# Second layer of a graph network: gathers that count on four semaphores in turn, each issued when the one four before it has landed

## The chip, the core and the metric

The kernel runs on one core of one Trainium2 chip. The metric is the device time of one execution in microseconds (us). A core has five engines that run their own instruction streams and meet at semaphores: TensorE (PE in the profile; PEld is its weight load), VectorE (DVE), ScalarE (ACT), GpSimd (POOL) and SyncE (SP), which here only issues DMAs. Each stream is read by the engine's sequencer, which waits on semaphores, does register arithmetic, issues DMAs and hands the rest to the engine.

## The reference

Four message-passing layers over 12,500 nodes of 32 features and 400,000 edges, each followed by a residual sum and a layer normalisation. The change touches the second, an equivariant convolution. Cut to what matters:

```python
src, dst = edge_index
R = relu(abs_distances[:, None] @ w1 + b1) @ w2 + b2   # radial network, 64 hidden, per edge
Y = spherical_harmonics(rel_vec)
Fj = features[src]                                     # gather of node rows, one per edge
for i, (mo, lo) in enumerate(RS):                      # RS = [(8, 0), (8, 1)]
    for j, (mi, li) in enumerate(RS):
        ...
        acc += NORM[i] * einsum('euv,ef,evi,ofi->euo', Rb[..., k], Yf, Fb, C)
out = zeros.at[dst].add(msg)                           # sum over the edges of a node
x = layernorm(x + out)
```

## The kernel before

Edges are padded and taken in G = 196 groups of 2048, a group as T = 16 columns of 128 edges (one edge a partition). In the second layer a loop handles four groups in each iteration; I call the work on one group a step. What each engine does in a step:

- **POOL** fetches the node rows `x[src]` of a group, `gathers(n)` (lines 1981 to 1994): 16 indirect DMAs, each of 128 rows of 32 floats from the table `d_tab` into one column of `xg[k]`, with k the group's parity. Before the first it waits for the group's indices (`li`, L1985) and for the buffer (`fxg`, L1987, given free by ACT's `spread`); before the ninth for `half` (L1991), which PE raises in the fourth part of a step. All 16 count on one semaphore, `g0` or `g1`, by 16 each. POOL waits for no landing before it issues the next one.
- **PE** computes the radial network's output for 2 columns at a time (`radial`, L2247, into the two buffers `pR`), sums early products (`pQ`, L2253), turns rows (`turned`, L2263) and moves messages to columns and back (`tp`, L2279 and L2290).
- **DVE** multiplies `pR` with the spread features (`products`, L2051 to L2062), sums (`sums`, L2071), prepares the next group in `head` (L2040, which waits for that group's gathers) and does `tail` and `scan`. `products` waits for `pR` (L2048); PE in turn waits until DVE has emptied a `pR` (L2241).
- **ACT** computes the hidden layer (L2160), spreads features (L2170 to L2175) and stores results.
- **SP** issues the step's loads: `e9` (L1954), four rows of `m` (L1147), `wrow` (L1948) and the indices (L1140).

Two groups of `xg` exist, so POOL may be up to two groups ahead of DVE. The first layer has an indirect DMA of another kind, which the change does not touch: `scatters` adds 128 rows to `d_acc`, 16 a group, on four semaphores `bank0` to `bank3` in turn, and there POOL does wait for the landing of the one four before (L1388 to L1394):

```python
i = t % BANKS
e.wait_ge(S(f"bank{i}"), it * 128 + (k * (T // BANKS) + t // BANKS + 1) * 16 ...)
...
e.indirect_dma_start(out=d_acc[i], ..., compute_op=ALU.add).then_inc(S(f"bank{i}"), 16)
```

The third layer's gathers (L2527) count on one semaphore a group and wait for no landing.

Of the kernel before, what the change touches and what calls it, by code (L numbers as in the profile page):

```python
# [23 lines left out]
G = 196  # L24
# [105 lines left out]
def bc(ap, axis, n):  # L130

    a = ap.unsqueeze(axis)
    shape = list(a.shape)
    shape[axis] = n
    return a.broadcast_to(shape)
# [16 lines left out]
def gnn_kernel(nc, a, out):  # L152
# [7 lines left out]
    def S(name):  # L160
        if name not in sems:
            keep = name.startswith(lasting)
            sems[name] = spare.pop() if spare and not keep else ctx.enter_context(nc.semaphore(f"{name}_{next(serial)}"))
        return sems[name]
# [6 lines left out]
    total = {}  # L171
# [8 lines left out]
    def sb(stack, name, shape, dt=F32):  # L180
        made[0] += 1
        return stack.enter_context(nc.sbuf_tensor(f"{name}_{made[0]}", shape, dt))
# [41 lines left out]
    with ctx:  # L224
# [42 lines left out]
        with ExitStack() as st, nc.Block() as block:  # L267
# [7 lines left out]
            @block.sync  # L275
            def _(e):
                e.dma_start(dA[:, :], a["dst_f"][1:EP + 1].rearrange("(p m) -> p m", p=P)).then_inc(S("ld"), 16)
                e.dma_start(dB[:, :], a["dst_f"][0:EP].rearrange("(p m) -> p m", p=P)).then_inc(S("ld"), 16)
                e.dma_start(d_srcf.rearrange("(p m) -> p m", p=P), a["src_f"].rearrange("(p m) -> p m", p=P)
                            ).then_inc(S("cp"), 16)  # L280
                e.dma_start(d_dstf[0:EP].rearrange("(p m) -> p m", p=P), a["dst_f"][0:EP].rearrange("(p m) -> p m", p=P)
                            ).then_inc(S("cp"), 16)
                e.dma_start(d_dstf[EP:EP + 1].rearrange("(a m) -> a m", a=1),
                            a["dst_f"][EP:EP + 1].rearrange("(a m) -> a m", a=1)).then_inc(S("cp"), 16)
                e.wait_ge(S("cp"), 48)
                e.sem_inc(S("cp"), -48)
# [417 lines left out]
        with ExitStack() as st:  # L704
            first = sb(st, "first", [1, NWIN])
# [154 lines left out]

        early.close()
        KR = -(-max(k for _, _, k in RUNS) // 2)
        PU = 4
        HEADS = ((0, 2), (2, 8), (8, WPC))
# [1021 lines left out]
        with ExitStack() as st:  # L1886
# [34 lines left out]
            with nc.Block() as block:  # L1921
# [53 lines left out]
                @block.gpsimd  # L1975
                def _(e):
                    for k in range(2):
                        e.sem_inc(S(f"fxg{k}"), 1)
                        e.sem_inc(S("half"), 1)

                    def gathers(n):

                        k = n % 2
                        e.wait_ge(S(f"li{n}"), 16)
                        e.sem_inc(S(f"li{n}"), -16)  # L1985
                        e.wait_ge(S(f"fxg{k}"), 1)
                        e.sem_inc(S(f"fxg{k}"), -1)  # L1987
                        for t in range(T):
                            if t == T // 2:
                                e.wait_ge(S("half"), 1)  # L1990
                                e.sem_inc(S("half"), -1)  # L1991
                            e.indirect_dma_start(out=xg[k][:, t, :], out_offset=None, in_=d_tab,  # L1992
                                                 in_offset=bass.IndirectOffsetOnAxis(ap=s_i[n][:, t:t + 1], axis=0)
                                                 ).then_inc(S(f"g{k}"), 16)

                    with e.Fori(0, G // 4) as it:
                        for n in range(4):
                            gathers(n)
                    for k in range(2):
                        e.wait_ge(S("half"), 1)  # L2000
                        e.sem_inc(S("half"), -1)
                        e.wait_ge(S(f"fxg{k}"), 1)
                        e.sem_inc(S(f"fxg{k}"), -1)
                        e.wait_ge(S(f"g{k}"), G // 2 * 256)
                        e.inc_swdge_sem([S(f"g{k}")], [G // 2 * 256], mode="sub")

                @block.vector
                def _(e):
# [22 lines left out]
                        e.sem_inc(S(f"fmg{k}"), 1)  # L2031

                    def head(n, count):
                        e.wait_ge(S(f"g{n % 2}"), count + total.get(f"g{n % 2}", 0))
                        e.sem_inc(S("past_" + e.engine.name), 1)
                        e.wait_ge(S(f"le{n}"), 16)
                        e.sem_inc(S(f"le{n}"), -16)
                        of = xg[n % 2][:, :, 8:32].rearrange("p t (v i) -> p t v i", i=3)
                        for i in range(3):
                            last = e.tensor_tensor(hp[:, i, :, :, :], bc(of[:, :, :, i], 1, 3), bc(e9[n][:, :, :, i], 3, 8),  # L2040
                                                   ALU.mult)
                        last.then_inc(S("hd"), 1)
# [54 lines left out]
                    def scan(n):  # L2097
                        scan_dve(e, b, n, tp[n % 2][:, :], ALU.mult, ALU.add)
                        e.sem_inc(S(f"fmg{n % 2}"), 1)

                    def step(n, count=0, first=False, last=False):
                        k = n % 2

                        e.wait_ge(S("hf"), 1)
                        e.sem_inc(S("hf"), -1)
                        if not first:
                            e.wait_ge(S("qc"), 1)
                            e.sem_inc(S("qc"), -1)
                        for u in range(8):
                            if u > 4:  # L2110
                                e.wait_ge(S("vq"), 1)
                                e.sem_inc(S("vq"), -1)
                            products(k, u)
                            if not first:
                                if u == 0:
                                    sums(1 - k, 7)
                                if u in (1, 2, 3):
                                    tail((n + 3) % 4, u - 1)
                                if u == 6:
                                    scan((n + 3) % 4)  # L2120
                            if u == 2 and not last:
                                head((n + 1) % 4, count)
                            if u > 2:
                                sums(k, u - 1)

                    head(0, 256)
                    step(0, 256, first=True)
                    with e.Fori(0, G // 4 - 1) as it:
                        for n in range(4):
                            step((n + 1) % 4, it * 512 + ((n + 2) // 2 + 1) * 256)  # L2130
                    step(1, G // 2 * 256)
                    step(2, G // 2 * 256)
                    step(3, last=True)
                    sums(1, 7)
                    e.wait_ge(S("qc"), 1)
# [1483 lines left out]
```

## Time and profile before

| | |
|---|---|
| three runs, us | 21,079.26, 21,099.42, 21,148.51 (median 21,099.42) |
| span of the profiled execution, us | 21,051.3; the median run lies 48.1 above it |
| granted TensorE clock over the span, share of 2.4 GHz | 0.730 |
| busy over the span | PE 13,080.7 us, DVE 11,189.2, POOL 11,766.6, ACT 3,072.5 |
| gathers of the second layer | 3136, from 6,679.4 to 12,457.9 us |

The span runs from the first to the last instruction of one execution; the profiled execution's time beyond that span is not listed apart, so the median run stands in for it. Busy times are of engines, not of their sequencers: waiting, register work and DMA issue count as idle. The second layer's edge loop is the stretch between about 6,680 and 12,520 us, 28% of the span; the tables that follow take their rows from 7,000 to 12,000 us, inside that loop.

### The profile page before, as it was taken

How to read it: one execution, taken by the hardware profiler on the slowest of the kernel's cores; microseconds unless marked ns; L12 is line 12 of the kernel's file. 1: busy time of each engine (PE TensorE's matmuls, PEld its weight loads, DVE VectorE, ACT ScalarE, POOL GpSimd, SP SyncE). 2: the span in 40 equal slices, each digit the busy share in tenths (PEclk: the TensorE clock that was granted, in tenths of full speed). 3: DMA queues.
4: the chain of work that ended last, by engine and by line, in shares of the span. 5: the costliest groups of instructions: out<-in, count | busy, mean ns of one | idle time of the engine just before them, and what ended most of it. 6: DMA issues, size and time to landing. Idle time of an engine off the chain costs nothing. (4 is left out here: it accounts for less than half of the span.)

```text
span 21051.3 us, 290806 instructions
## 1 busy us (share of the span) xinstructions
PE 13080.7 (62%) x92471; PEld 7364.9 (35%) x92471; DVE 11189.2 (53%) x19689; ACT 3072.5 (15%) x5120; POOL 11766.6 (56%) x10055
## 2 busy tenths in 40 slices
PE   0565555555554677676766653555555555699999
PEld 0344333333333444444444431211122112355554
DVE  2565544444443777777777763322223222567777
ACT  0222222222221111111111110111111111000000
POOL 4788888888886555555555554666666665100000
PEclk6565555555556888888888876666666666799999
DMA  7344444444444222222222212333333333478887
GB/s 276 47 39 37 37 38 39 36 38 37 37 38 47 46 48 48 47 49 47 48 47 47 48 38 36 72 70 72 72 70 72 70 71 68 125 255 293 291 292 267
DMA packets 3778478, 1817.18 MB, mean 86 GB/s; under 512 B 2956641, under 2 KB 3551914, under 8 KB 3758858
## 3 DMA queue, kind: packets, MB, share of 16 engines
q1 hardware_dynamic: 1777244, 1336.91, 22.9%
q0 software_dynamic: 669312, 166.80, 10.3%
q10 hardware_dynamic: 1330864, 300.38, 7.8%
q8 instruction: 539, 8.83, 0.2%
q14 instruction: 519, 4.25, 0.1%
HBM read 1474.43 MB, written 392.90 MB: 89 GB/s over the span
## 5 line engine op out<-in xcount | busy, mean ns | idle before, releaser
L1992 POOL DMA_INDIRECT xg<-d_tab,s_i x3136 | 3217.7, 1026 | 2637.8 <-POOLq L1987 1537.5
L2527 POOL DMA_INDIRECT xg<-d_tab,s_i x3136 | 3015.2, 961 | 1907.8 <-issue 958.8
L2247 PE MATMUL pR<-w,H 128*128 128x384 f32 x6272 | 2691.1, 558 | 1466.0 <-PEq L2241 939.7
L1394 POOL DMA_INDIRECT d_acc<-AG,ix x1568 | 2470.9, 1576 | 527.2 <-issue 461.7
L1394 POOL DMA_INDIRECT d_acc<-T,ix x1568 | 2468.6, 1574 | 525.3 <-issue 436.1
L2915 PE MATMUL pacc<-nodes,HB 128*32 128x512 fp8e4 x47040 | 2661.1, 380 | 54.2 <-PEq L2959 54.2
L2564 DVE TENSOR_TENSOR_SCAN U<-mU,U,up 128x512 f32<-128x512 f32 x392 | 501.5, 1279 | 3344.4 <-DVEq L2563 2767.9
L2247 PEld LDWEIGHTS pR<-w,H 128*128 128x128 f32 x6272 | 1217.9, 214 | 2574.8 <-issue 2219.6
L2687 PE MATMUL hb<-U,Wbc 128*128 128x512 f32 x784 | 655.8, 932 | 2203.6 <-PEq L2681 1973.1
L1747 PE MATMUL pm<-ms,eq 128*128 128x32 f32 x6272 | 1364.3, 399 | 930.6 <-PEq L1745 926.7
L2915 PEld LDWEIGHTS pacc<-nodes,HB 128*32 128x32 f16 x47040 | 1260.1, 97 | 1328.2 <-issue 66.8
L1747 PEld LDWEIGHTS pm<-ms,eq 128*128 128x128 f32 x6272 | 1342.0, 329 | 974.8 <-issue 974.2
L1025 PE MATMUL pw<-ok,ol 128*128 128x392 bf16 x4048 | 1309.9, 460 | 341.7 <-PEq L1023 280.3
L1013 DVE TENSOR_SCALAR ok<-iotak,kt 128x392 bf16<-128x392 f16 x4048 | 1371.2, 390 | 0.0
L2884 DVE TENSOR_SCALAR nodes<-packed 128x1792 int32<-128x1792 int32 x840 | 917.6, 1092 | 758.3 <-DVEq L2882 758.1
L2687 PEld LDWEIGHTS hb<-U,Wbc 128*128 128x128 f32 x784 | 193.5, 286 | 2316.0 <-issue 2310.8
L2071 DVE TENSOR_REDUCE Q<-AG 128x64 f32<-128x1024 f32 x784 | 948.7, 1210 | 0.0
L2060 DVE TENSOR_TENSOR AG<-pR,FG 128x512 f32<-128x512 f32 x784 | 538.0, 686 | 763.3 <-DVEq L2048 715.1
L1709 PE MATMUL sr<-ids,two 2*128 2x512 bf16 x784 | 410.5, 524 | 807.1 <-PEq L1712 804.7
L2885 DVE TENSOR_SCALAR nodes<-packed 128x1792 int32<-128x1792 int32 x840 | 911.9, 1086 | 0.0
L2253 PEld LDWEIGHTS pQ<-PP,ident 128*128 128x128 f32 x6272 | 803.2, 199 | 179.2 <-issue 85.6
L2253 PE MATMUL pQ<-PP,ident 128*128 128x128 f32 x6272 | 807.2, 282 | 78.5 <-issue 74.4
(338 smaller groups left out, 17526.0 us busy)
## 6 DMA issues: line engine op xcount, KB each, us to landing
packed<-d_A SPq DMA_DIRECT2D x420, 1792.0 KB
row<-d_m SPq DMA_DIRECT2D x1568, 64.0 KB
xg<-d_tab,s_i POOLq DMA_INDIRECT x6272
wrow<-d_w SPq DMA_DIRECT2D x196, 512.0 KB
d_scan<-so ACTq DMA_DIRECT2D x392, 256.0 KB
d_A<-stage ACTq DMA_DIRECT2D x97, 784.0 KB, 10.9
d_ea<-in_ea_t ACTq DMA_DIRECT2D x1, 50176.0 KB
d_exp<-T ACTq DMA_DIRECT2D x1, 50176.0 KB, 249.0
```

The lines of the kernel that those rows point to most:

```text
L1013: last = e.tensor_scalar(ok[:, i, :], A["iotak"][:, :], kt[:, 2, s + i:s + i + 1], kt[:, 1, s + i:s + i + 1], ALU.is_equal, ALU.mult)
L1025: last = e.matmul(A["pw"][w % 2][:, 0:KW], A["ol"][u % RU][:, i, :], A["ok"][u % RU][:, i, :], start=(u % 2 == 0 and i == 0), stop=(u % 2 ...
L1394: e.indirect_dma_start(out=d_acc[i], out_offset=bass.IndirectOffsetOnAxis(ap=ix[k][:, t:t + 1], axis=0), in_=mo[k][:, t * F:(t + 1) * F], ...
L1747: last = e.matmul(pm[:, t, :], eq[k][:, t, :], ms[:, t % CH * ST + t // CH, :], start=True, stop=True)
L1992: e.indirect_dma_start(out=xg[k][:, t, :], out_offset=None, in_=d_tab, in_offset=bass.IndirectOffsetOnAxis(ap=s_i[n][:, t:t + 1], axis=0)) ...
L2071: e.tensor_reduce(Q[k][:, :, 2 * u:2 * u + 2, :].rearrange("p r t u -> p t r u"), Pr[u % 3].rearrange("p t (r u) c -> p t r u c", u=8), ax ...
L2247: last = e.matmul(pR[u % 2][:, j, 0:384], H[k][:, (2 * u + j) * P:(2 * u + j + 1) * P], w2[:, :], start=True, stop=True)
L2253: last = e.matmul(pQ[:, :, :], ident[:, :], PP[:, :, :, c, :].rearrange("p u t r -> p (u t) r"), start=(c == 0), stop=(c == 15))
L2527: e.indirect_dma_start(out=xg[n][:, j * ST + c, :], out_offset=None, in_=d_tab, in_offset=bass.IndirectOffsetOnAxis(ap=s_i[d][:, col:col + ...
L2884: e.tensor_scalar(low, both, SMALL, None, ALU.bitwise_and)
L2885: e.tensor_scalar(high, both, 4, SMALL, ALU.logical_shift_right, ALU.bitwise_and).then_inc(S(f"un{u}"), 1)
L2915: end = e.matmul(pacc[k][32 * g:32 * (g + 1), :], HB[i][:, b0 + bb, 32 * h:32 * (h + 1)], of, start=(begins and h == 0), stop=(ends and h ...
```

## The change

Gather t of a group now counts on semaphore `gx{t % 4}`. Before each gather but the first four of all, POOL waits until that semaphore shows every earlier gather on it as landed, 64 a group and 16 for each quarter inside it. DVE's `head` waits for the four semaphores instead of one. The loop of POOL is turned by one group (one group ahead of it, three behind it), so that the value waited for is never zero. At the end POOL clears four semaphores instead of two. Nothing else in the program differs.

```diff
-                    def gathers(n):
+                    def gathers(n, group):
                         k = n % 2
                         e.wait_ge(S(f"li{n}"), 16)
...
                             if t == T // 2:
                                 e.wait_ge(S("half"), 1)
                                 e.sem_inc(S("half"), -1)
+                            landed = group * 64 + t // 4 * 16
+                            if not (type(landed) is int and landed == 0):
+                                e.wait_ge(S(f"gx{t % 4}"), landed)
+                                e.sem_inc(S("past_" + e.engine.name), 1)
                             e.indirect_dma_start(out=xg[k][:, t, :], out_offset=None, in_=d_tab,
                                                  in_offset=bass.IndirectOffsetOnAxis(ap=s_i[n][:, t:t + 1], axis=0)
-                                                 ).then_inc(S(f"g{k}"), 16)
-
-                    with e.Fori(0, G // 4) as it:
+                                                 ).then_inc(S(f"gx{t % 4}"), 16)
+
+                    gathers(0, 0)
+                    with e.Fori(0, G // 4 - 1) as it:
                         for n in range(4):
-                            gathers(n)
+                            gathers((n + 1) % 4, it * 4 + n + 1)
+                    for n in range(1, 4):
+                        gathers(n, G - 4 + n)
...
                     def head(n, count):
-                        e.wait_ge(S(f"g{n % 2}"), count + total.get(f"g{n % 2}", 0))
-                        e.sem_inc(S("past_" + e.engine.name), 1)
+                        for q in range(4):
+                            e.wait_ge(S(f"gx{q}"), count)
+                            e.sem_inc(S("past_" + e.engine.name), 1)
                         e.wait_ge(S(f"le{n}"), 16)
...
-                    head(0, 256)
-                    step(0, 256, first=True)
+                    head(0, 64)
+                    step(0, 128, first=True)
                     with e.Fori(0, G // 4 - 1) as it:
                         for n in range(4):
-                            step((n + 1) % 4, it * 512 + ((n + 2) // 2 + 1) * 256)
+                            step((n + 1) % 4, it * 256 + (n + 3) * 64)
```

POOL's stream, one group inside the loop, before. The names in brackets are the semaphores waited for, under the names that their slots had first: `tab_105` is the group's `li`, `n_sg1_83` its `fxg`, `n_fpw_84` is `half`.

```order
L1992 DMA xg_210<-d_tab,s_i_196 128x32 [waits tab_105,n_sg1_83]
L1992 DMA xg_210<-d_tab,s_i_196 128x32 x7
L1992 DMA xg_210<-d_tab,s_i_196 128x32 [waits n_fpw_84]
L1992 DMA xg_210<-d_tab,s_i_196 128x32 x7
```

The first half of the same group now; the second half reads alike, with `n_fpw_84` at its head.

```order
L1994 ISA [waits tab_105,n_sg1_83]
L1996 DMA xg_210<-d_tab,s_i_196 128x32 [waits gx0_123]
L1996 DMA xg_210<-d_tab,s_i_196 128x32 [waits gx1_124]
L1996 DMA xg_210<-d_tab,s_i_196 128x32 [waits gx2_125]
L1996 DMA xg_210<-d_tab,s_i_196 128x32 [waits gx3_126]
L1994 REGISTER_ALU
L1996 DMA xg_210<-d_tab,s_i_196 128x32 [waits gx0_123]
L1996 DMA xg_210<-d_tab,s_i_196 128x32 [waits gx1_124]
L1996 DMA xg_210<-d_tab,s_i_196 128x32 [waits gx2_125]
L1996 DMA xg_210<-d_tab,s_i_196 128x32 [waits gx3_126]
```

Two waits a group have become eighteen, and four register instructions compute the values; the gathers stand in the same order.

DVE's stream around `head` in a step inside the loop, before (`g0_87` is the group's gather count, `pm_95` its `le`, `cnt_73` is `pR`, `eqd_65` is `tz`):

```order
L2060 TENSOR_TENSOR T_13<-pR_229,FG_221 128x2x256 [waits cnt_73]
L2062 TENSOR_TENSOR T_13<-pR_229,FX_223 128x2x256
L2088 TENSOR_TENSOR tv<-tv 128x384 [waits eqd_65]
L2034 ISA
L2040 TENSOR_TENSOR hp<-xg_209,e_201 128x384 [waits g0_87,pm_95]
L2040 TENSOR_TENSOR hp<-xg_209,e_201 128x384 x2
```

And now:

```order
L2069 TENSOR_TENSOR T_13<-pR_229,FG_221 128x2x256 [waits cnt_73]
L2071 TENSOR_TENSOR T_13<-pR_229,FX_223 128x2x256
L2097 TENSOR_TENSOR tv<-tv 128x384 [waits eqd_65]
L2043 ISA
L2049 TENSOR_TENSOR hp<-xg_209,e_201 128x384 [waits gx0_123,gx1_124,gx2_125,gx3_126,pm_95]
L2049 TENSOR_TENSOR hp<-xg_209,e_201 128x384 x2
```

`head` has three waits more, at the same place behind three products; no DVE instruction has moved.

## Rows read from the trace of the kernel before

**Rows 1.** The page: the profiled execution's span.
```profile
span 21051.3 us, 290806 instructions
```
**Rows 2.** L1992 alone: duration min/median/max, first and last start; who waited for it.
```profile
L1992 POOL DMA_INDIRECT xg<-d_tab,s_i x3136: 940/947/3056, 6679.4 to 12457.9; - x196
...
  DVE hp L2040: 13.8, 1
```
**Rows 3.** Windows, 7000 to 12000 us: engines' busy time, granted clock, DMA share.
```profile
7000.00:12000.00 5000.00, 3493.16 (x13238) 2152.87 (x13238) 3698.02 (x5257) 722.46 (x1524) 2788.62 (x2715) 0.86 0.21 48
```
**Rows 4.** Groups on DVE, 7000 to 12000 us: busy, mean ns | idle before, releasers.
```profile
L2060 DVE TENSOR_TENSOR AG<-pR,FG 128x512 f32<-128x512 f32 x677 | 464.3, 686 | 649.1 <-DVEq L2048 612.1 <-remote 30.2 <-issue 4.3
...
L2040 DVE TENSOR_TENSOR hp<-xg,e 128x384 f32<-128x384 f32 x510 | 303.5, 649 | 0.0
...
L2060 DVE TENSOR_TENSOR T<-pR,FG 128x512 f32<-128x512 f32 x339 | 233.0, 687 | 363.1 <-DVEq L2048 345.7 <-issue 10.2 <-remote 6.6
L2051 DVE TENSOR_TENSOR PP<-pR,FG 128x512 f32<-128x512 f32 x340 | 232.9, 685 | 288.0 <-DVEq L2048 206.6 <-remote 52.6 <-issue 21.5
```
**Rows 5.** Groups on POOL, 7000 to 12000 us.
```profile
L1992 POOL DMA_INDIRECT xg<-d_tab,s_i x2715 | 2789.7, 1028 | 2211.7 <-POOLq L1987 1248.0 <-issue 840.1 <-POOLq L1991 109.5
```
**Rows 6.** Windows of three single steps: PE, PEld, DVE, ACT, POOL busy, clock.
```profile
7751.20:7773.50 22.30, 18.14 (x81) 11.32 (x80) 21.68 (x33) 4.26 (x9) 15.44 (x15) 1.00 0.28 62
8009.70:8034.40 24.70, 20.25 (x90) 13.52 (x89) 21.69 (x33) 5.94 (x10) 13.60 (x15) 0.95 0.29 65
...
8387.70:8422.00 34.30, 21.12 (x81) 12.73 (x80) 22.02 (x33) 4.26 (x9) 16.78 (x18) 0.80 0.19 42
```
**Rows 7.** Timeline of PE, 9013 to 9025 us: start, duration, instruction, idle before.
```profile
9018.35 0.27 PE L2253 MATMUL pQ<-PP,ident 128*128 128x128 f32 x1 [1.85 <-issue]
...
9020.50 0.46 PE L2279 MATMUL tp<-ident,mg 128*128 128x128 f32 x1 [1.03 <-issue]
...
9024.62 0.98 PE L2247 MATMUL pR<-w,H 128*128 128x384 f32 x1 [1.52 <-PEq L2241]
```
**Rows 8.** Timeline of PE one step later, 9044.7 to 9050 us.
```profile
9047.16 0.63 PE L2279 MATMUL tp<-ident,mg 128*128 128x128 f32 x4 [0.41 <-issue]
```
**Rows 9.** Timeline of POOL, 9018 to 9046 us.
```profile
9020.83 0.95 POOL L1992 DMA_INDIRECT xg<-d_tab,s_i  x1 [0.30 <-issue]
9033.93 0.94 POOL L1992 DMA_INDIRECT xg<-d_tab,s_i  x1 [12.16 <-POOLq L1987]
...
9044.11 1.39 POOL L1992 DMA_INDIRECT xg<-d_tab,s_i  x1 [0.30 <-POOLq L1985]
```
**Rows 10.** Timeline of SP, 9015 to 9026 us, and 9046 to 9052.5 us.
```profile
9018.34 5.68 SPq L1147 DMA_DIRECT2D row<-d_m  x4
...
9047.66 1.84 SPq L1147 DMA_DIRECT2D row<-d_m  x4
```
**Rows 11.** SP's row loads, L1147 of the second layer: ns min/median/max.
```profile
L1147 SPq MOVE row<-d_m x768: 2/29/1427, 6704.5 to 12396.6; - x192
L1147 SPq FUSED_REGOPS  x720: 2/37/1383, 6703.1 to 12395.9; - x180
```
**Rows 12.** The same loads in the first layer, L1348.
```profile
L1348 SPq MOVE row<-d_m x768: 3/29/398, 667.7 to 6449.5; - x192
L1348 SPq FUSED_REGOPS  x576: 5/37/343, 668.1 to 6449.4; - x192
```
**Rows 13.** The first layer's scatters, L1394.
```profile
L1394 POOL DMA_INDIRECT d_acc<-AG,ix x1568: 1546/1554/2309, 653.7 to 6564.9; - x196
```
**Rows 14.** DMA queues, 9001.1 to 9003.6 us: packets, MB, share of 16 engines.
```profile
q0 software_dynamic: 32, 0.02, 4.0%
...
xg<-d_tab,s_i POOLq DMA_INDIRECT x2
```
**Rows 15.** DMA queues, 9001.1 to 9006.15 us.
```profile
q0 software_dynamic: 96, 0.05, 7.0%
...
xg<-d_tab,s_i POOLq DMA_INDIRECT x4
```
**Rows 16.** DMA queues, 7000 to 12000 us.
```profile
q14 instruction: 212, 1.74, 0.1%
```

More of the change, by code:

```diff
@@ L2003, in _ @@
                         e.sem_inc(S(f"fxg{k}"), -1)
-                        e.wait_ge(S(f"g{k}"), G // 2 * 256)
-                        e.inc_swdge_sem([S(f"g{k}")], [G // 2 * 256], mode="sub")
+                    for q in range(4):
+                        e.wait_ge(S(f"gx{q}"), G * 64)
+                        e.inc_swdge_sem([S(f"gx{q}")], [G * 64], mode="sub")
                 @block.vector
@@ L2033, in head @@
                     def head(n, count):
-                        e.wait_ge(S(f"g{n % 2}"), count + total.get(f"g{n % 2}", 0))
-                        e.sem_inc(S("past_" + e.engine.name), 1)
+                        for q in range(4):
+                            e.wait_ge(S(f"gx{q}"), count)
+                            e.sem_inc(S("past_" + e.engine.name), 1)
                         e.wait_ge(S(f"le{n}"), 16)
@@ L2124, in step @@
                                 sums(k, u - 1)
-                    head(0, 256)
-                    step(0, 256, first=True)
+                    head(0, 64)
+                    step(0, 128, first=True)
                     with e.Fori(0, G // 4 - 1) as it:
                         for n in range(4):
-                            step((n + 1) % 4, it * 512 + ((n + 2) // 2 + 1) * 256)
-                    step(1, G // 2 * 256)
-                    step(2, G // 2 * 256)
+                            step((n + 1) % 4, it * 256 + (n + 3) * 64)
+                    step(1, G * 64 - 64)
+                    step(2, G * 64)
                     step(3, last=True)
```

## Prediction

> **What bounds the kernel now.** I read the page first, then the second layer alone. Its edge loop runs from 6,679.4 us (first gather) to just behind 12,457.9 (last) [rows 2], in a span of 21,051.3 [rows 1]. The other layers run the same instructions before and after, so only this loop can change.
>
> In the window from 7,000 to 12,000 us the DVE groups count steps: `head` has three products a step, 510 in all, so 170 steps of 5,000 / 170 = 29.41 us [rows 4]. DVE is busy 3,698.0 us there, 21.75 a step [rows 3]. Nearly all its idle time stands before the first product on a fresh `pR`: 649.1 + 363.1 + 288.0 = 1,300.2 us, 7.65 a step, and the wait named is L2048, for `pR` [rows 4]. Before `head`, where DVE waits for the gathers, the idle time is 0.0 [rows 4]; in the whole layer `head` waited for a gather once, 13.8 us [rows 2]. So the gathers come in time. POOL needs 2,789.7 + 840.1 us ("issue") for 2,715 gathers, 1.337 each, 21.4 us for 16, and spends the rest waiting, most of it (1,248.0) at L1987 for a buffer [rows 5]. POOL is far from the bound; DVE waiting for PE is.
>
> Why is PE late? Three single steps show it [rows 6]: 22.3, 24.7 and 34.3 us long, with DVE busy 21.7 to 22.0 in each. The work is the same, only the waiting differs. PE's work isn't the reason: 18.1 to 21.1 us busy, at a granted clock of 1.00, 0.95 and 0.80 of 2.4 GHz; the clock is low where PE idles. The timeline of a stalled step shows PE's instructions coming one by one, with 1.03, 1.85 us of "issue" before single ones, waiting for nothing that the profile shows [rows 7]; one step later four transposes together take 0.63 us [rows 8]. SP is slow in the same microseconds: its four row loads take 5.68 us, against 1.84 at the other place [rows 10]. A register move of theirs takes up to 1,427 ns, median 29 [rows 11]. I call this the crawl: sequencers of two engines slow together. DVE then starves for `pR`.
>
> What stands beside it? A burst of gathers. The last of this burst starts at 20.83 us past 9,000, PE is back to large pieces at 24.62, and no gather starts until 33.93 [rows 9, 7]. The first layer is the control: it issues the same row loads, beside indirect DMAs that wait for the one four before, and there no move takes over 398 ns [rows 12]. Those are scatters, though, of 1,554 ns each [rows 13], against 947 [rows 2].
>
> **The change part by part.**
>
> *POOL's waits.* Sixteen waits a step are added. What is queued behind each is the rest of the group, and behind that the next group's waits; `head` waits for them. Is there a price? A typical gather takes 0.947 us [rows 2] and 0.30 between [rows 9], so 1.25. The gather four before ends 3 x 1.25 + 0.30 = 4.05 us before the one that waits would start. In the window from 9,001.1 to 9,003.6 two gathers were issued and 32 packets of the software queue moved; to 9,006.15 four were issued and 96 packets had moved, so one gather is 32 packets and three had moved [rows 14, 15]. The first started at the window's opening and so ended by about 9,002.1: it landed within 1.5 us of its end. 1.5 against 4.05: the wait is over before it matters. I estimate nothing, covered by the three gathers between; without that cover it would be about 1.5 us a gather, 24 a step. The bound from above stands under the third rival.
>
> *POOL's register work.* Four instructions a step, each at 29 to 37 ns by the nearest rows, SP's moves and fused operations [rows 11]: nothing, since the sequencer runs ahead of the gathers. The bound in a crawl is 1.4 us each [rows 11], 5.6 a step; POOL's 21.4 would be 27.0, still below 29.41.
>
> *How far POOL's sequencer runs ahead.* Before, it may pass everything up to the next wait: at 9,044.11 the wait at the next group's start (L1985) is already behind it while gathers of this group are still to run [rows 9]. Now it may hand out at most four gathers that have not landed. This is the only thing in the change that touches what PE and SP see.
>
> *DVE's `head`.* Three waits more, behind products of 0.69 + 0.68 us and `tv` [rows 4], while DVE's sequencer runs ahead. I estimate nothing; at 0.70 us each in a crawl (two of them make PE's gap of about 1.4), 2.1 us against 0.69 + 0.68 + about 0.55 for `tv` (an estimate, a little under the 649 ns of a `head` product of its shape [rows 4]) would leave 0.16 a step, 31 us over 195 steps: the bound.
>
> *What the four semaphores ask.* `head` now waits for the same 16 landings: no later than before, if POOL's pace holds.
>
> *Moved groups.* POOL's loop is turned by a group, in the same order: nothing.
>
> **The sum, if the crawl goes.** I take it that the bounded run-ahead is what keeps the first layer clean. Then the step falls to what the least stalled ones show: 22.3 at best, 24.7 for one with some waiting left [rows 6]; I take 23.5, the middle. 29.4 - 23.5 = 5.9 us by 195 steps (196 groups, the first fills) = 1,150 us. The span becomes 21,051.3 - 1,150 = 19,901; the profiled execution lies 48.1 below the median of 21,099.42, so I say 19,950. POOL at 21.4 a step stays just below 23.5, and PE at 18.1 [rows 6] well below. Its own range: all DVE waiting gone, 7.65 x 195 = 1,492, gives 19,607; 24.7 a step, 917 saved, gives 20,182; half the waiting, 746, gives 20,353. I take 19,700 to 20,350.
>
> **Rivals.** The bound of what a run can tell from no change is about 0.3%, 63 us.
>
> *Same: the crawl stays.* For it: the landings are already quick, within 1.5 us, so waiting for the one four before changes neither pace nor traffic: the same DMAs move at the same times, every 1.25 us. The first layer may be clean because a scatter takes 1,554 ns, not 947. Then the waits before `pR` stay at 7.65 a step, and the sum is zero to +31: about 21,100, between 21,035 and 21,160. Another mechanism gives the same time: sequencers that stand still for their own instructions. The instruction queue moved 212 packets in 170 steps, 1.25 a step for all engines [rows 16]; a stall in most steps on PE and SP together is more than I would expect of so few, and the wait at a branch would not end with the gathers. The Trainium skill ("Runtime: NRT & Kernel Launch", section "Instruction fetch mechanics") says that a taken branch outside the window forces a fetch before execution goes on; by that rule the stalls are fetches and the change leaves them. The trace speaks for the gathers, but does not exclude it.
>
> *A part.* The crawl grows thinner: bursts of four in flight still disturb. Between 20,353 and 21,035.
>
> *Slower: POOL becomes the bound.* Before, POOL's sequencer had no wait inside a half group. If it too crawls while gathers run, each wait and its count cost it time: two instructions at 0.70 us and the gather's own issue at 0.70 make 2.1 us a gather, 33.6 us a step against 29.41, +4.2 by 195 = 819, so 21,920. The point at which it decides: 29.41 / 16 = 1.84 us a gather. What speaks for it is that the first layer's gated DMAs go at 1,554 ns + 0.30 = 1.85 [rows 13, 9], just there; against it, that duration is the scatter's own work and not the wait. The Trainium skill ("TensorE: Matmul & The Clock Gate", section "Architectural detail: the array is 16× 32×32, not 1× 128×128") gives GpSimd a queue eight deep in strict order. The trace agrees, with gathers still to run behind a wait that was passed [rows 9]; by that rule alone the change only takes cushion away, down to four, and gains nothing.
>
> **How the numbers follow.** Crawl gone 0.45; a part of it 0.10; same 0.25; slower 0.20. The likeliest gives 19,950. For 8 in 10 the range reaches from 19,700 over the partial and the same case to 21,200; it leaves out the slower case and little of the fast end. Faster 0.55, same 0.25, slower 0.20.
>
> **What would show it.** *Right:* the longest move and fused operation of L1147 in the second layer fall from 1.4 us to some 400 ns; the idle time of DVE before the three products on `pR` falls from 7.65 us a step to below 2; the granted clock in 7,000 to 11,000 us rises above 0.86 [rows 3]; the last gather starts at about 11,300. L1996 still takes 947 ns, with little idle time put down to `gx`. *Wrong to the same side:* the crawl rows as before, L1996 at 1.25 us apart. *Wrong to the slower side:* POOL idle before L1996 for `gx` in most gathers, over 1.84 us apart, and DVE waiting at `head`. A last way to be wrong: the stalls go, but PE or POOL, at 21 us busy both, then set a step above 24.7. That ends in the upper part of the range.

## The result: 0.8% faster, and the profile after

The changed kernel takes 20,920.47 us (median of 4, 20,896.18 to 20,949.39), the kernel before beside it 21,089.34 (21,059.18 to 21,148.51): a ratio of 0.9921, 95% interval 0.9906 to 0.9937. Faster, as forecast, but by some 169 us and not by 1,150. (One kernel below, e10, was profiled in a disturbed execution, at a granted clock of 0.56, so its rows are not read.)

From the profile of the changed kernel, first the gathers by themselves (L1996 is the former L1992): duration min/median/max in ns, first and last start, then what POOL waited for in front of them (us, times), and who waited for one.

```profile
L1996 POOL DMA_INDIRECT xg<-d_tab,s_i x3136: 938/944/3062, 6658.7 to 12388.4; - x196
...
  POOLq L1987: 1561.8, 152
  issue: 805.8, 2443
  DMA xg<-d_tab,s_i: 174.2, 516
...
  DVE hp L2049: 8.3, 1
```

POOL's new wait ended last ahead of 516 gathers of 3,136, with 174.2 us of idle time in all. That is 0.34 us a time, and a gather that waits for nothing ("issue") has 805.8 / 2,443 = 0.33 us of idle time in front of it as well: the usual gap. So the wait held next to nothing back. The price that I put at nothing was that small. From first gather to last the loop takes 12,388.4 - 6,658.7 = 5,729.7 us, against 12,457.9 - 6,679.4 = 5,778.5 [rows 2].

Then the groups on DVE from 7,000 to 12,000 us, as in [rows 4]; the window row as in [rows 3]; and SP's row loads as in [rows 11].

```profile
L2069 DVE TENSOR_TENSOR AG<-pR,FG 128x512 f32<-128x512 f32 x683 | 468.0, 685 | 794.5 <-DVEq L2057 759.8 <-remote 25.7 <-issue 7.2
...
L2049 DVE TENSOR_TENSOR hp<-xg,e 128x384 f32<-128x384 f32 x510 | 302.6, 648 | 0.0
...
L2069 DVE TENSOR_TENSOR T<-pR,FG 128x512 f32<-128x512 f32 x341 | 234.2, 687 | 333.1 <-DVEq L2057 298.9 <-remote 20.4 <-issue 12.1
L2060 DVE TENSOR_TENSOR PP<-pR,FG 128x512 f32<-128x512 f32 x341 | 233.3, 684 | 115.4 <-DVEq L2057 61.9 <-PE pR L2256 23.0 <-issue 22.8
```

```profile
7000.00:12000.00 5000.00, 3494.55 (x13301) 2149.46 (x13299) 3721.66 (x5288) 724.06 (x1536) 2827.45 (x2728) 0.87 0.20 48
```

```profile
L1147 SPq MOVE row<-d_m x768: 2/29/712, 6672.9 to 12331.5; - x192
L1147 SPq FUSED_REGOPS  x720: 2/37/1395, 6672.8 to 12330.8; - x180
```

DVE's wait for `pR` is 794.5 + 333.1 + 115.4 = 1,243.0 us in 170 steps, 7.31 a step where it was 7.65. SP's longest move fell from 1,427 to 712 ns, but a fused operation still takes up to 1,395 ns, and the clock went from 0.86 to 0.87 only. The crawl is there as before.

Only 49 us of the gain are seen in this loop. The two profiled executions differ by 21,051.3 - 20,947.3 = 104 us. Of these, 21 lie ahead of the loop (its first gather starts at 6,658.7 and not at 6,679.4), and 30 in the third layer's loop, where nothing was changed. Its gathers before, then now:

```profile
L2527 POOL DMA_INDIRECT xg<-d_tab,s_i x3136: 939/947/1412, 12932.3 to 17851.7; - x196
```

```profile
L2536 POOL DMA_INDIRECT xg<-d_tab,s_i x3136: 938/944/1412, 12862.6 to 17752.0; - x196
```

17,752.0 - 12,862.6 = 4,889.4 us, before 17,851.7 - 12,932.3 = 4,919.4. With the same gathers in that layer the runs below give 4,874 to 4,923 us, so one profile can't tell 30 us there from chance.

### The profile page after: what moved, and what is told of

It reads as the page before. It is cut to its first block and busy times, and to the rows that moved or that the text cites. A ratio compares the mean times of both kernels' runs of the same rounds, so it can differ in the third digit from the quotient of the medians.

```text
span 20947.3 us, 295438 instructions
## 1 busy us (share of the span) xinstructions
PE 13050.8 (62%) x92471; PEld 7352.1 (35%) x92471; DVE 11193.0 (53%) x19689; ACT 3069.2 (15%) x5120; POOL 11774.1 (56%) x10055
## 3 DMA queue, kind: packets, MB, share of 16 engines
q1 hardware_dynamic: 1777244, 1336.91, 22.7%
## 5 line engine op out<-in xcount | busy, mean ns | idle before, releaser
L1996 POOL DMA_INDIRECT xg<-d_tab,s_i x3136 | 3245.5, 1035 | 2560.6 <-POOLq L1987 1561.8
L1394 POOL DMA_INDIRECT d_acc<-AG,ix x1568 | 2465.6, 1572 | 527.2 <-issue 467.8
L1394 POOL DMA_INDIRECT d_acc<-T,ix x1568 | 2465.1, 1572 | 523.1 <-issue 442.3
```

Source lines behind the costliest of these rows:

```text
L1394: e.indirect_dma_start(out=d_acc[i], out_offset=bass.IndirectOffsetOnAxis(ap=ix[k][:, t:t + 1], axis=0), in_=mo[k][:, t * F:(t + 1) * F], ...
```

## Experiments

Names used in the expectations: the theories T1 and T2 (told in that of e1), then D (the number of gathers in flight sets the crawl) and P (their pace sets it). "Two deep" means that a gather waits for the landing of the one two before; the change is four deep. `half` is POOL's wait ahead of a group's ninth gather. No kernel leaves work out; e6, e8, e9 and e12 to e18 add clears. The kernel before ran again beside each set of runs, with medians from 21,022 to 21,089 us, and each ratio is to the runs beside it. The table gives the median time, the ratio to the kernel before with its interval, the second layer's loop (first to last start of a gather) and DVE's idle time before products on a fresh `pR`, per step, counted as above (three `head` products a step). Loop and wait are those of one profiled execution each.

| kernel | time, us | ratio | loop, us | wait for `pR`, us a step |
|---|---|---|---|---|
| before | | 1 | 5,778.5 | 7.65 |
| the change | 20,920 | 0.9921 (0.9906 to 0.9937) | 5,729.7 | 7.31 |
| e1 loads after the burst | 20,816 | 0.9892 (0.9870 to 0.9914) | 5,542.7 | 6.15 |
| e2 eight deep | 21,128 | 1.0044 (1.0027 to 1.0060) | 5,773.8 | 7.60 |
| e3 two deep | 20,955 | 0.9962 (0.9947 to 0.9977) | 5,703.9 | 1.54 |
| e4 counting alone | 21,068 | 1.0012 (1.0000 to 1.0024) | 5,802.5 | 7.66 |
| e5 three deep | 20,723 | 0.9823 (0.9807 to 0.9839) | 5,504.1 | 5.91 |
| e6 clear of 32 columns | 20,905 | 0.9927 (0.9906 to 0.9947) | 5,675.8 | 7.32 |
| e7 two deep, without `half` | 20,936 | 0.9925 (0.9909 to 0.9942) | 5,714.0 | 1.47 |
| e8 as e6, without `half` | 21,071 | 0.9997 (0.9987 to 1.0007) | 5,869.7 | 8.28 |
| e9 pace 1.61 us | 20,492 | 0.9749 (0.9733 to 0.9766) | 5,238.6 | 1.19 |
| e13 same clears, bunched | 20,586 | 0.9780 (0.9763 to 0.9797) | 5,384.8 | 4.02 |
| e14 pace 1.50 us | 20,058 | 0.9533 (0.9516 to 0.9550) | 4,838.9 | 0.36 |

**Which part of the change counts, and is it the depth?** Five kernels: SP's `e9` and row loads held back until a burst has landed; eight, two and (after their results) three gathers deep; and the counting without waits. The edits are cut to their main lines.

```diff
 e1, SP, ahead of the e9 load:
+    e.wait_ge(S("quiet"), 1); e.sem_inc(S("quiet"), -1)
 e1, POOL, behind a group's last gather:
+    for q in range(4): e.wait_ge(S(f"gx{q}"), group * 64 + 64)
+    e.sem_inc(S("quiet"), 1)
 e2, POOL (head waits for all eight):
-    landed = group * 64 + t // 4 * 16                  # on gx{t % 4}
+    landed = group * 32 + t // 8 * 16                  # on gy{t % 8}
 e3 (and e5 with 3 for 2), POOL:
-    landed = group * 64 + t // 4 * 16
+    landed = group * 64 + ((t - 2) // 4 + 1) * 16     # on gx{(t - 2) % 4}
 e4, POOL (head waits for the four of its buffer):
-    e.wait_ge(S(f"gx{t % 4}"), landed)
-    e.indirect_dma_start(...).then_inc(S(f"gx{t % 4}"), 16)
+    e.indirect_dma_start(...).then_inc(S(f"gy{k}{t % 4}"), 16)
```

> The changed kernel, and besides: POOL tells SP when all 16 gathers of a group have landed, and SP waits for that ahead of the edge features (e9) and row loads of a step, so that no load of SP's is issued while a burst of gathers is under way. Theory T1, the prediction's (the crawl comes with gathers, and their number in flight sets it): the crawl stays, time 20,920 or a little more. Theory T2, formed after the result: the crawl starts when SP issues a load into a running burst and lasts until the burst has landed. Then L1147's moves in the second layer stay under 400 ns, DVE's wait for pR falls from some 7.3 us a step to 2 or 3, a step takes 24 to 25 us against 29.3, and the time is 20,920 - 195 x 4.8 = about 19,980 (19,800 to 20,300). A third (SP's loads come too late): a step above 29.3, over 21,000.

> The changed kernel with eight semaphores in turn: POOL waits for the gather eight before, with the same 16 waits a group, and head for eight semaphores. If the gain of 169 us comes from the depth of four, this is the time before, 21,090 (the row of the wait passed while eight gathers were still to run says that eight is no bound). If it comes from the form of the wait or from where the code now stands, this is as the changed kernel, 20,920. By T2 the crawl is the same as in both: moves up to 0.7 to 1.4 us, about 29.4 us a step.

> The changed kernel, but each gather waits for the landing of the one two before. T1: fewer in flight, so the crawl falls, L1147's longest moves with it, and the time goes below 20,700. T2: the crawl stays while a burst lasts; the landing takes 1.1 to 1.5 us and the gather two before ended 1.55 us before, so a gather takes 1.3 to 1.5 us in place of 1.25, bursts and crawls are longer by up to 3 us a step, and the time is 20,900 to 21,300.

> The change without its waits: the gathers count on four semaphores a buffer in turn, POOL waits for no landing, head waits for four semaphores. If the gain comes from POOL's waits: 21,090, as before. If it comes from the counting, from head's longer row of waits or from where the code stands: 20,920. T2: the crawl as in both.

> The changed kernel, but each gather waits for the one three before. With two deep the slow moves of SP were gone, with four they were all there; two deep also spread the gathers from 1.25 to 1.67 us apart (median). Theory D (the number in flight sets the crawl): at three, SP's slow moves and DVE's waits for pR are between those two. Theory P (the pace sets it): three deep hardly slows the pace (two deep takes 3.3 us from a start to the start two later; over three that is 1.1, under 1.25), so the crawl is all there and the time is that of the changed kernel, about 20,900.

Counting alone gives 1.0012 and eight deep 1.0044, so the gain is not from the counting, from `head`'s longer row of waits or from the form of POOL's wait. How long POOL sat idle where a landing came last (us, times) in e2, in e5 and, with the other causes, in e3, to be set beside the 174.2 us of the change:

```profile
  DMA xg<-d_tab,s_i: 23.2, 76
```

```profile
  DMA xg<-d_tab,s_i: 420.4, 739
```

```profile
  issue: 1173.0, 2113
  DMA xg<-d_tab,s_i: 749.7, 699
  POOLq L1991: 556.8, 176
```

That is 0.31 us a time in e2, 0.34 in the change, 0.57 in e5 and 1.07 in e3, against a usual gap of 0.33: only from three deep on does the wait hold gathers back, and there DVE's wait for `pR` falls, to 5.91 and 1.54 us a step. The change's 7.31 can't be put down to it. Among the kernels whose gathers stay at 1.25 us with no landing that holds them back, before, e2, e4, e6 and e8, the wait lies anywhere from 7.32 to 8.28.

At two deep the crawl is all but gone, yet DVE now waits for the gathers themselves, as its groups show:

```profile
L2069 DVE TENSOR_TENSOR AG<-pR,FG 128x512 f32<-128x512 f32 x688 | 469.0, 682 | 0.0
L2049 DVE TENSOR_TENSOR hp<-xg,e 128x384 f32<-128x384 f32 x516 | 301.6, 639 | 957.4 <-DVEq L2046 957.4
```

957.4 / 172 steps = 5.6 us a step at `head`: POOL becomes the bound at two deep and not at four, though by landings that it waits for and not, as the rival had it, by slow instructions of its own. Of the forecasts for two deep, T1's (below 20,700) missed on time, and T2's (the crawl stays) on the wait for `pR`. Three deep came out between two and four on the wait for `pR`, as D had it; P had forecast no change from four. Dropping `half` as well (e7) changed little, 0.9925 (0.9909 to 0.9942), with 975.6 us at `head`; the 20,500 to 20,600 that POOL's throughput would have given did not come.

```diff
 e7, on e3, POOL ahead of a group's ninth gather:
-    e.wait_ge(S("half"), 1); e.sem_inc(S("half"), -1)
```

> Two deep, and POOL no longer waits for PE's fourth part (half) ahead of a group's ninth gather. Two deep had DVE wait 4 to 6 us a step at head for the last gathers, POOL standing still some 4 us at half or at the buffer. If POOL's throughput is what is left (16 x 1.67 = 26.7 us), a step falls from 29.1 to 27 and the time to 20,500 to 20,600. If half was what kept the gathers off something else (loads, stores), the crawl or longer gathers come back and the time stays at 20,950.

T2 fell with e1: 20,816 us and 6.15 us a step where it had about 19,980 and 2 to 3. SP's fused operations are fast again when its loads come after the burst, at 311 ns at most (a move still takes up to 722), but PE and DVE stall all the same. SP's rows, then the timelines of PE and of DVE:

```profile
L1147 SPq MOVE row<-d_m x768: 2/29/722, 6732.6 to 12156.4; - x192
L1147 SPq FUSED_REGOPS  x720: 3/42/311, 6732.6 to 12155.6; - x180
```

```profile
9013.33 1.46 PE L2266 MATMUL pR<-w,H 128*128 128x384 f32 x4
9014.63 0.81 PE L2282 MATMUL turned<-hp,ident 128*128 128x384 f32 x2
9025.50 2.26 PE L2266 MATMUL pR<-w,H 128*128 128x384 f32 x3 [10.06 <-PEq L2260]
```

```profile
9025.17 0.69 DVE L2079 TENSOR_TENSOR T<-pR,FG 128x512 f32<-128x512 f32 x1 [9.65 <-DVEq L2067]
```

PE's products for `pR` began at 9,013.33 and took 1.46 us; DVE's wait for them ended only at 9,025.17, ten microseconds late, after the last gather of that burst (9,021.95, 0.94 us). PE's ends are modelled. SP's row loads began at 9,025.29 only, so a stall needs no load of SP's under way. What came late is the end of DVE's wait; whether PE's signal was late or DVE's sequencer, the profile doesn't tell.

**Pace or number in flight?** Two deep had not only fewer in flight; it also spread the gathers. To part the two I went back to the kernel before, which waits for no landing, and slowed POOL with clears of a tile that nothing reads (in e9 and later a part of the tile `T1` that the layer doesn't use; it has nothing to do with theory T1).

```diff
 e6 (32 columns), e9 (455), e14 (330), on the kernel before:
+    e.wait_ge(S("fc"), 1); e.sem_inc(S("fc"), -1)      # e9, e14 alone: at most four clears under way
+    e.memset(scr[:, t % 4, :], 0.0).then_inc(S("fc"), 1)
     e.indirect_dma_start(out=xg[k][:, t, :], ...)
 e6: scr[:, t, :], and one wait for the 16 clears of the group before ahead of a group
 e13: as e9, but all eight clears ahead of each eight gathers
 e8: as e6, half dropped
```

> The kernel before, without any wait for landings; POOL clears 32 columns of a tile that nothing reads ahead of each gather, to spread the gathers by 0.2 to 0.45 us. D: the crawl stays as before, time 21,032 or more (POOL's 21.4 us a step become 25 to 28). P: the crawl goes although no landing is waited for: SP's moves of L1147 under 400 ns, DVE's wait for pR below 3 us a step, a step of 26 to 28 us, bound by POOL, time 20,500 to 20,900.

> The slower pace by a cleared tile, no wait for landings, and no wait for half. P: crawl gone, POOL's 25 to 28 us a step without standing still, a step of 25.5 to 28 us, time 20,250 to 20,700: faster than the changed kernel. D: crawl as before, 21,000 or more.

> The kernel before, no landing waited for; ahead of each gather POOL clears 455 columns (some 0.48 us by POOL's other clears), four clears at most under way. A clear of 32 columns had vanished in the 0.30 us between gathers and left the pace at 1.25 us; this one should give 1.55 to 1.65. P (the pace sets the crawl): SP's slow moves gone, DVE's wait for pR 2 us a step or less, and DVE waits at head for gathers instead, a step of some 27.5 to 29.5 us, time 20,500 to 21,000. D (the number in flight, landing waits): DVE's wait for pR stays at 6 to 7.5 us, SP's moves stay slow, time 21,050 to 21,500.

> The run with 455-column clears (pace 1.61 us, 20,490 us), with the same clears and gathers but eight clears together ahead of each eight gathers, so that POOL does the same work at the same mean pace, and the gathers inside an eight follow each other at 1.25 us again. If what helped is the spacing from gather to gather (P), some crawl comes back: DVE's wait for pR 3 to 6 us a step, time 20,600 to 21,000. If it is the mean pace or POOL's clears as such, it stays at 20,490 (20,450 to 20,550).

> The same kernel as the one with 455-column clears, with 330 columns: a pace of 1.50 us in place of 1.61, two buffers, half kept. If the crawl is as good as gone at 1.50 too, POOL needs 24 us a step in place of 25.8 and a step falls from 26.7 to 25 or 25.5: 20,490 - 195 x 1.5 = 20,200 (20,130 to 20,300). If the crawl is partly back, DVE's wait for pR rises from 1.2 us a step to 3 or more and the time to 20,450 to 20,700.

e6 did not test what it was for. POOL's timeline shows the clear inside the 0.30 us that had been between gathers; from 9,002.85 to 9,004.11 is 1.26 us:

```profile
9002.85 0.95 POOL L1998 DMA_INDIRECT xg<-d_tab,s_i  x1 [0.17 <-issue]
9003.79 0.15 POOL L1997 MEMSET scr<- 128x32 f32 x1
9004.11 0.95 POOL L1998 DMA_INDIRECT xg<-d_tab,s_i  x1 [0.17 <-issue]
```

It still gained 0.7%, with a wait for `pR` of 7.32, like the change and without a wait for any landing; without `half` (e8) the gain was gone, 0.9997 (0.9987 to 1.0007), and the forecast for P with it. So some tenths of a per cent come and go with small shifts of POOL, and the change's 0.8% may be of this kind.

With a real change of pace (e14: from 9,009.61 to 9,011.11, 1.50 us) the picture turns:

```profile
9009.61 0.95 POOL L1998 DMA_INDIRECT xg<-d_tab,s_i  x1 [0.16 <-POOLq L1996]
9010.56 0.39 POOL L1997 MEMSET T<- 128x330 f32 x1
9011.11 0.95 POOL L1998 DMA_INDIRECT xg<-d_tab,s_i  x1 [0.16 <-POOLq L1996]
```

DVE's groups of e14, 7,000 to 11,000 us, then POOL's, the window row of that stretch, and SP's row loads:

```profile
L2068 DVE TENSOR_TENSOR AG<-pR,FG 128x512 f32<-128x512 f32 x648 | 441.6, 682 | 0.0
L2048 DVE TENSOR_TENSOR hp<-xg,e 128x384 f32<-128x384 f32 x486 | 286.2, 643 | 434.2 <-DVEq L2045 425.2 <-DMA xg<-d_tab,s_i 9.0
L2059 DVE TENSOR_TENSOR PP<-pR,FG 128x512 f32<-128x512 f32 x325 | 221.8, 683 | 6.2 <-DVEq L2056 5.6
L2068 DVE TENSOR_TENSOR T<-pR,FG 128x512 f32<-128x512 f32 x324 | 221.8, 685 | 51.7 <-issue 43.7 <-DVEq L2056 6.5 <-PE pR L2255 1.2
```

```profile
L1998 POOL DMA_INDIRECT xg<-d_tab,s_i x2592 | 2542.3, 981 | 452.4 <-POOLq L1996 421.5 <-issue 28.3 <-POOL T L1997 2.6
L1997 POOL MEMSET T<- 128x330 f32 x2592 | 1011.4, 390 | 1.5
```

```profile
7000.00:11000.00 4000.00, 3058.43 (x12638) 1929.36 (x12637) 3507.99 (x5024) 688.79 (x1458) 3546.28 (x5184) 0.96 0.25 57
```

```profile
L1147 SPq MOVE row<-d_m x768: 2/29/456, 6673.0 to 11434.8; - x192
L1147 SPq FUSED_REGOPS  x720: 2/37/532, 6672.9 to 11434.7; - x180
```

57.9 us of waiting for `pR` in 162 steps, 0.36 a step; a step of 4,000 / 162 = 24.7 us; a granted clock of 0.96. Part of the wait has moved to `head`, 434.2 / 162 = 2.7 us, since POOL's own pace, 16 x 1.50 = 24.0 us a step, is now the bound: busy or in the gaps between its own instructions for all of these 4,000 us (2,542.3 + 452.4 + 1,011.4 + 1.5). The crawl itself is nearly gone: PE's idle time of "issue" ahead of its products and transposes in these 4,000 us is 97.1 + 14.4 us, before it was 285.3 + 159.4 and 52.6 ahead of `pQ`. No landing is waited for, so it takes no wait on landings to end the crawl. D is not quite out by this alone: if a landing takes as long as before, fewer gathers are under way at a time at a slower pace. The kernel came in at 20,058, under the 20,130 to 20,300 expected.

e13 is the control: the same clears and the same gathers, but the gathers of an eight 1.25 us apart again (9,000.47, 9,001.75, 9,003.00 and so on, then 3.43 us of clears). Its DVE groups on a fresh `pR` from 7,000 to 11,500 us, SP's moves, and those of e9:

```profile
L2069 DVE TENSOR_TENSOR AG<-pR,FG 128x512 f32<-128x512 f32 x654 | 447.7, 685 | 264.1 <-DVEq L2057 237.0 <-remote 18.1 <-issue 6.9
L2069 DVE TENSOR_TENSOR T<-pR,FG 128x512 f32<-128x512 f32 x328 | 225.2, 687 | 335.7 <-DVEq L2057 302.3 <-remote 20.5 <-issue 9.5
L2060 DVE TENSOR_TENSOR PP<-pR,FG 128x512 f32<-128x512 f32 x328 | 224.4, 684 | 55.1 <-DVEq L2057 31.9 <-DVEq L2117 8.9 <-PE pR L2256 4.9
```

```profile
L1147 SPq MOVE row<-d_m x768: 2/16/1376, 6674.7 to 11977.8; - x192
```

```profile
L1147 SPq MOVE row<-d_m x768: 2/29/498, 6683.2 to 11839.9; - x192
```

The signs of the crawl come back: 654.9 / 163 = 4.02 us of waiting for `pR` a step against 1.19, a longest move of 1,376 ns against 498, and 321.0 + 22.7 us of "issue" on PE from 7,000 to 11,000 us against 90.5. So the clears as such don't end it; the spacing from gather to gather counts. The times of the two don't show this: e13's loop is 146 us longer, but in both POOL has no time to spare, and e13's takes longer for the same work. Its groups from 7,000 to 11,000 us, in e9 and in e13:

```profile
L1998 POOL DMA_INDIRECT xg<-d_tab,s_i x2394 | 2408.1, 1006 | 413.2 <-POOLq L1996 402.2 <-issue 11.0
L1997 POOL MEMSET T<- 128x455 f32 x2394 | 1184.1, 495 | 1.3
```

```profile
L1999 POOL DMA_INDIRECT xg<-d_tab,s_i x2331 | 2316.6, 994 | 688.4 <-issue 680.4 <-POOLq L1997 4.9 <-POOLq L1988 2.7
L1998 POOL MEMSET T<- 128x455 f32 x2328 | 997.9, 498 | 0.1
```

The sums, 4,006.8 and 4,003.0 us, fill the 4,000. That is 1.67 and 1.72 us a gather, 0.7 us a step and so about 140 us of the 146. Pauses seem to help too: at 4.02 the wait is still well under 7.65.

**How far does it carry?** The same with four buffers for gathered rows (two in a free part of the tile `T1`), without `half`, on the changed kernel; and with clears in the third layer, whose gathers the change does not touch.

```diff
 e10, e11, e12, e15, e16:
+    xg += [T1[:, 32:48, :], T1[:, 48:64, :]]           # xg[n], fxg{n} for xg[n % 2], fxg{n % 2}
 e12, e16: a clear of 270 columns ahead of each gather; e15: 350; e10, e11: none, two and three deep
 e16, and e17 (330) and e18 (295) with two buffers and half as e14, third layer:
+    e.memset(clr[:, c % 2, :], 0.0).then_inc(S("fc"), 1)
     e.indirect_dma_start(out=xg[n][:, j * ST + c, :], ...)
```

> Two deep, no half, and four buffers for gathered rows in place of two (the two more in a part of T1 that the layer does not use then), so that POOL does not stand still until a buffer is free. Two deep had no crawl but a POOL of 26.7 us a step plus 3 to 5 us of standing still. If that was all: DVE's wait at head falls from 5.7 us to some 3, a step to 26.7 to 27.5, time 20,450 to 20,650. If gathers that run without a pause bring the crawl back: 20,900 or more.

> Three deep, no half, four buffers. Against two deep it tells what the pace does without pauses: at 1.25 to 1.45 us the gathers need 20 to 23 us a step. P: the crawl is there in part (more than two deep), a step of 26 to 29 us, 20,400 to 21,000; if POOL's own pace then follows from the crawl, DVE's wait for pR is 4 to 6 us a step.

> The changed kernel (four deep), no half, four buffers, and a clear of 270 columns ahead of each gather for a pace of 1.40 to 1.50 us. P: this pace is between the two seen; if the crawl needs the full pace, it is gone, POOL needs 22.4 to 24 us a step, and a step falls to 24 to 25.5 us: time 20,000 to 20,300, the fastest. If 1.45 is still too fast, the wait for pR stays at 5 us or more and the time at 20,600 to 20,900.

> The four-buffer run with 1.45 us had a part of the crawl left (DVE's wait for pR 3.0 us a step, some steps at 21.5, some above 33). With 350 columns the pace is 1.52: if the rest of the crawl goes, the step is POOL's, 24.3 to 25 us against 25.4, time 20,050 to 20,200; if a part stays, 20,215 or more.

> The four-buffer run with 1.45 us (20,216), and the same clears of 270 columns ahead of each gather of the third layer, whose gathers follow each other at 1.25 us and beside which SP's instructions are slow too (DVE waits 2,957 of 4,400 us there, POOL busy or issuing 3,540). If that layer is held by the same crawl, its loop falls from 4,900 us to POOL's 16 x 1.45 = 23.2 us a step, 4,550 to 4,700, and the time to 19,870 to 20,050. If it is held by something else, POOL's slower pace makes no gain or a loss: 20,200 to 20,500.

> The kernel before with two buffers and half, and clears of 330 columns (a pace of 1.50 us) in the second layer and the third. The second layer alone gave 20,058 at this pace; the third fell from some 4,900 us to 4,600 at 1.45 with a rest of slow instructions. By P both are clean and bound by POOL: third layer 16 x 1.50 = 24 us a step, 4,700 us, and 20,058 - 200 = about 19,860. If the third layer wins by more than its pace allows, its bound is another.

> The same with 295 columns, 1.47 us, between the pace with a rest of the crawl (1.45) and the one without (1.50). If the crawl is gone at 1.47: a step of 23.6 us in the second layer, 23.5 in the third, 19,700 to 19,780. If it comes back in part, no faster than the run at 1.50.

| kernel | time, us | ratio | loop of layer 2, us |
|---|---|---|---|
| e10 two deep, four buffers | 20,951 | 0.9967 (0.9953 to 0.9982) | |
| e11 three deep, four buffers | 20,998 | 0.9983 (0.9972 to 0.9995) | 5,728.7 |
| e12 pace 1.45, four buffers | 20,216 | 0.9619 (0.9603 to 0.9635) | 4,981.5 |
| e15 pace 1.52, four buffers | 20,138 | 0.9574 (0.9557 to 0.9591) | 4,910.3 |
| e16 as e12, third layer too | 19,708 | 0.9369 (0.9352 to 0.9385) | 4,803.8 |
| e17 pace 1.50, both layers | 19,991 | 0.9507 (0.9491 to 0.9524) | 4,863.9 |
| e18 pace 1.47, both layers | 19,816 | 0.9423 (0.9408 to 0.9439) | 4,819.9 |

More buffers without `half` give next to nothing (e11: a wait for `pR` of 7.33 a step, where P had 4 to 6), and e10 did not give the 20,450 to 20,650 that would have come if POOL's standing still was all. This speaks against D: with the same bound of three in flight e5 gained 1.8% and e11 0.2%.

From which pace on the crawl goes: at 1.45 (e12) the wait is 3.2 us a step, at 1.47 (e18) 1.3, at 1.50 (e14) 0.36. This is no sharp edge. e16 has the same second layer as e12, instruction for instruction, and there the wait is 1.4 and the loop 178 us shorter; e17 has that of e14, with 0.62. The third layer gains in the same way. Its gathers in e16:

```profile
L2543 POOL DMA_INDIRECT xg<-d_tab,s_i x3136: 949/950/1208, 11934.3 to 16532.6; - x196
```

16,532.6 - 11,934.3 = 4,598.3 us, against 4,919.4 before: slower gathers, a faster loop. e16 is the fastest version found, 6.3% under the kernel before, and faster than the 19,870 to 20,050 expected, since its second layer gained as well without being changed. e17 shows the price of going too slow there: 1.50 us makes the third layer's loop 4,748.5 us, about the 196 x 24.0 = 4,704 that POOL needs. e17 (expected about 19,860) and e18 (19,700 to 19,780) came out slower than forecast.

## Why the prediction was wrong, point by point

- **What bounds the kernel: right.** DVE waits for `pR`, PE is held up by a crawl that comes with gathers. e14 takes the crawl away and the step falls to 24.7 us, now set by POOL, in the range of 22.3 to 24.7 that I read from the least stalled steps [rows 6].
- **POOL's waits cost nothing: right** (0.34 us of idle time where a landing came last, against the usual 0.33, and `head` waited for a gather 8.3 us, once). Register work, DVE's three waits, the turned loop: nothing to be seen, and e4, which has the counting and the three waits of DVE, moves the time by 0.12%. The bound that I gave for `head` should have been 2.1 - 0.69 - 0.68 - 0.55 = 0.18 us a step, 35 us and not 31; nothing rests on it.
- **The step that failed** is the sentence "I take it that the bounded run-ahead is what keeps the first layer clean", and with it the term 5.9 us by 195 steps = 1,150 us. In the loop it measured 49 us, 169 in the whole time. Handing out at most four gathers that have not landed left the crawl as it was, 7.31 us a step against 7.65; a slower pace ends it with no wait for landings at all, 0.36 in e14. The first layer's scatters go at 1.85 us by my own sum, and that fits their clean rows [rows 12, 13] better than their four semaphores; no run changed the first layer, so this is not shown. I had this as a point for the rival "same" and gave it 0.25; the same rows that made the wait free (landing within 1.5 us, 4.05 us of cover) should have told me that a free wait changes no pace.
- **The direction was right, but not by the mechanism, as far as is shown.** The wait held next to no gather back, e6 gains 0.7% without it, and only 49 of the 169 us are seen in the loop. By its time the result lies in the rival "a part" (0.10), by its rows it is "same". That my range holds it is no merit of the forecast: it was drawn wide enough to take in these rivals.
- **The slower rival** (POOL the bound) did not come at four deep: POOL shows no wait of 0.70 us an instruction, which is what I bounded it with. POOL as the bound is what stops two deep, by landings waited for.
- **Fetches as the cause: not borne out.** The kernels of e9 and e13 issue the same instructions in another order, and the wait for `pR` is 1.19 in one and 4.02 in the other. The instruction queue moved as many packets a step with the crawl as without, from 7,000 to 11,000 us 168 in 136 steps before and 204 in 162 in e14. That a fetch takes longer beside gathers is not excluded.

What stays open: by what path close gathers hold up PE, DVE and SP, and whether it is their pace or the number under way at a time; and what the 169 us are, since one profile of each kernel shows 49 in the loop, and e6 and e2 show that small shifts of POOL move the time by -0.7% and +0.4%.

## What to carry to other kernels

When indirect DMAs follow each other closely and other engines show idle time that nothing releases ("issue"), try spacing the DMAs before bounding how many are in flight: here a pause of 0.25 us a gather was worth 4.7%, the wait for landings 0.8%. A wait that the profile says will be free moves nothing in time, so ask by what it should change a neighbour's speed before counting on it. And when a working neighbour is taken as a control (the first layer), list every way in which it differs (operation, pace, depth) and test the cheapest to change alone.

## What the runs showed of the hardware

- Beside gathers of 128 rows at 1.25 us PE, DVE and SP stall, at 1.50 us hardly at all: over a change of a fifth in pace (e14) the wait for `pR` goes from 7.65 to 0.36 us a step, with 2.7 more at `head`, and SP's longest move from 1,427 to 456 ns. In between it varies: at 1.45 us the same code gave 3.2 (e12) and 1.4 (e16).
- A short operation of POOL (32 columns, 0.15 us) fits into the 0.30 us between two gathers: in e6 the pace stayed at 1.26 us.
- In a stall DVE's wait for PE's product ended some ten microseconds after PE's modelled end (e1): a wait on an engine can be long although that engine, by the profile, has long been done.
